# An eight-core audio tower: weights and first attention units loaded a stage ahead, and the residual row kept in SBUF

### Which function is being tuned?

```python
h = _L0_tok_ref(x, ...)                                   # two-tap conv gates, linear scan over time
h = h + _L0_attn_ref(_layernorm(h, axis=-1), ...)         # 8 heads of 16, softmax
h = h + _L0_ffn_ref(_layernorm(h, axis=-1), ...)          # 4 experts, see below
h = h + _L1_attn_ref(_layernorm(h, axis=-1), ...)         # retention with a decay matrix
h = h + _L1_ffn_ref(_layernorm(h, axis=-1), ...)          # depthwise conv, then top-16 attention
# one expert:
h = _ln(jax.nn.relu(x @ ew1 + eb1) @ ew2 + eb2, eg, ebeta)
qkv = h @ aiw + aib                                       # 16 heads of 16, softmax attention
h = o @ aow + aob
hf = _lstm_dir(h, wif, whf, bf)                           # forward LSTM, 749 steps
hb = _lstm_dir(h[:, ::-1], wibk, whbk, bbk)[:, ::-1]      # backward LSTM
...                                                       # two gates, decoder, layer norm
```

### What was edited?

Every stage's weights, and those biases that go with them, get SBUF tiles that outlive the stage before; that earlier stage issues the loads (`later`). h and n stay in SBUF from tok to encode and from decode to norm4; only norm1 still stores them, for decode, and that store is waited for in the LSTM. encode runs the experts in the order 2, 3, 0, 1 and keeps the last two in SBUF for the projection. The projection stage issues the attention's first units itself (unit 0 of the experts while the fourth expert is computed, units 1 and 2 behind it). From unit 9 of the experts' attention on, each unit also issues one load for xw; xw holds the weights of two experts early, loads the others in its first trip, and writes the first 8 steps of the LSTM's input into SBUF as well. In the LSTM the rescaling of history moves from GpSimd to ScalarE; the last 16 rows are split over three engines (5, 6, 5). In decode, scratch tiles share the space of the LSTM's weights.

```diff
+ENC_ORDER = (2, 3, 0, 1)
+LATER_UNIT = 9
+SUM_STORES = 16 * 2 * QUAD
+FIRST = 8
...
                 sp.dma_start(x_sb[:, b], x[:, b]).then_inc(x_loaded[b], 16)
-            for b in range(B):
-                sp.wait_ge(step, 4 * b + 4)
-                sp.dma_start(h_out[:, b], h_sb[:, b % 2]).then_inc(stored[b % 2], 16)
-            sp.wait_ge(stored[0], 16)
+            for load in later:
+                load(sp)
...
-            for b, (lo, hi) in enumerate(pieces):
-                sp.dma_start(h_sb[:, b], h_in[:, 0, lo:hi]).then_inc(loaded[b], 16)
-                if o_in is not None:
-                    sp.dma_start(o_sb[:, b], o_in[0][:, lo:hi]).then_inc(loaded[b], 16)
-                    sp.dma_start(sum_sb[:, b], sum_in[0][:, lo:hi]).then_inc(loaded[b], 16)
-            for b, (lo, hi) in enumerate(pieces):
-                new = fresh(b)
-                if h_out is not None:
+            for b, (lo, hi) in enumerate(pieces if o_in is not None else ()):
+                sp.dma_start(o_sb[:, b, 0:hi - lo], o_in[0][:, lo:hi]).then_inc(loaded[b], 16)
+                sp.dma_start(sum_sb[:, b, 0:hi - lo], sum_in[0][:, lo:hi]).then_inc(loaded[b], 16)
+            if stores is not None:
+                for b, (lo, hi) in enumerate(pieces):
                     sp.wait_ge(h_done, b + 1)
-                    sp.dma_start(h_out[:, 0, lo + new:hi], h_sb[:, b, new:]).then_inc(h_stored, 16)
-                if norm:
+                    sp.dma_start(stores.h_dram[:, 0, lo:hi], h_of(b)).then_inc(stores.h_stored, 16)
                     sp.wait_ge(ready, b + 1)
-                    sp.dma_start(n_out[:, 0, lo + new:hi], y_sb[:, b] if conv else n_sb[:, b, 1 + new:width + 1]).then_inc(n_stored, 16)
-            if h_out is not None:
-                sp.wait_ge(h_stored, 16 * N)
-            if norm:
-                sp.wait_ge(n_stored, 16 * N)
-            if pick is not None:
-                for n, (dst, src) in enumerate(((n_half, own[:, 0]), (h_half, own[:, 1]))):
-                    sp.wait_ge(own_done, 2 * n + 2)
-                    sp.dma_start(dst, src).then_inc(own_stored, 16)
-                sp.wait_ge(own_stored, 32)
+                    sp.dma_start(stores.n_dram[:, 0, lo:hi], n_of(b)).then_inc(stores.n_stored, 16)
+            if final is not None:
+                sp.wait_ge(h_done, 1)
+                sp.dma_start(final[:, 0], h_of(0)).then_inc(final_stored, 16)
+                sp.wait_ge(final_stored, 16)
...
+                if e == 2:
+                    ahead.wait_stored(sp, 1)
+                    ahead.put_unit(sp, 0, 0)
+            if experts == 1:
+                ahead.wait_parts(sp, 1)
+                ahead.put_parts(sp, 0, 0)
+                ahead.wait_values(sp, 1)
+                ahead.put_values(sp, 0, 0)
+            else:
+                for k in range(1, ahead.depth - 1):
+                    ahead.put_unit(sp, k, k)
...
-            for k in range(AHEAD - 1):
-                put_unit(sp, k, k)
+            ahead.wait_stored(sp, ahead.experts)
...
+                if 0 <= u - LATER_UNIT < len(later):
+                    if u == LATER_UNIT:
+                        for each in stored:
+                            sp.wait_ge(each, STORES * (LATER_UNIT - 1) // 2)
+                    later[u - LATER_UNIT](sp)
...
+                if i >= 2 and i - 2 < len(later):
+                    if i == 2:
+                        residual.wait(sp)
+                    later[i - 2](sp)
+                for d in range(D if i else 0):
...
-                if n >= 2 and j2 >= KEEP and g2 == 3:
-                    i, row = divmod(j2 - 2, KEEP)
-                    if i >= 1 and row < 4 * E:
-                        if row == 0:
-                            for g in range(GROUPS):
-                                pool.wait_ge(z_done[g], KEEP * i + 1)
-                                pool.wait_ge(now_done[g], KEEP * i)
-                        keep(i - 1, *divmod(row, 2 * E))
             for g in range(GROUPS):
-                pool.wait_ge(z_done[g], T)
                 pool.wait_ge(now_done[g], T)
-            for row in range(4 * E):
-                keep(T // KEEP - 1, *divmod(row, 2 * E))
+            for row in LAST_ROWS[2]:
+                there, inv = piece(T // KEEP - 1, *divmod(row, 2 * E))
+                nc.gpsimd.tensor_scalar(there, there, inv, None, ALU.mult).then_inc(kept, 1)
...
+                    i, row = divmod(j - 1, KEEP)
+                    if g == 3 and i >= 1 and row < 4 * E:
+                        if row == 0:
+                            for each in now_done:
+                                act.wait_ge(each, KEEP * i)
+                        there, inv = piece(i - 1, *divmod(row, 2 * E))
+                        nc.scalar.activation(there, there, ACT.Copy, scale=inv).then_inc(kept, 1)
...
+class NormEarly:
+
+
+    def __init__(self, nc, ctx, sems, name, w_o, cols, side="left", pick=None):
+        sb, sem = early_tools(nc, ctx, sems, name, side)
+        self.w_sb, self.col_sb = sb("w", [P, P]), sb("cols", [P, 5])
+        self.w_loaded = sem("w_loaded")
+        if pick is not None:
+            self.pick_sb = sb("pick", [P, 2])
+
+        def load(sp):
+            if pick is not None:
+                sp.dma_start(self.pick_sb[:], pick).then_inc(self.w_loaded, 16)
+            else:
+                sp.dma_start(self.w_sb[:], w_o).then_inc(self.w_loaded, 16)
+            sp.dma_start(self.col_sb[:], cols).then_inc(self.w_loaded, 16)
+        self.loads = [load]
+
+
...
+    def put_unit(self, sp, k, u):
+        self.put_parts(sp, k, u)
+        self.put_values(sp, k, u)
...
+        self.loads = [put_o, put_small] + [put_wi(e, d) for e in range(EARLY) for d in range(2)]
...
-    stage_tok(nc, a["x"], a["w_tok"], a["b_tok"], h0)
-    stage_norm(nc, "norm0", h0, n0)
-    o0 = attention("att0", as_source(n0), a["w_qkv0"], a["cols_qkv0"], a["bv0"], 1, 8, 1.0 / 4.0)
-    stage_norm(nc, "norm1", h0, n1, *by_batch(o0), a["wo0"], a["cols_o0"], h1)
...
+        with ExitStack() as front:
+            row = lambda name: front.enter_context(nc.sbuf_tensor(name, [P, T], F32))
+            h_row, n_row = row("h_row"), row("n_row")
+            project0 = ProjectEarly(nc, front, lasting, "att0p", 1, 8, a["w_qkv0"], a["cols_qkv0"], a["bv0"])
+            norm1 = NormEarly(nc, front, lasting, "norm1", a["wo0"], a["cols_o0"])
+            encode = EncodeEarly(nc, front, lasting, a["enc_w1"], a["enc_w2"], a["cols_enc"])
+            stage_tok(nc, a["x"], a["w_tok"], a["b_tok"], h_row[:], project0.loads + norm1.loads + encode.loads)
+            stage_norm(nc, "norm0", h_row[:], n_row[:])
+            o0 = attention("att0", as_source(n_row[:]), project0)
+            stage_norm(nc, "norm1", h_row[:], n_row[:], *by_batch(o0), norm1, stores=residual)
+            stage_encode(nc, n_row[:], encode, enc, encoded, project.loads)
...
+            oe, se, early = expert_attention("atte", enc, encoded, project, early_of, sums_stored, spare)
+            stage_lstm_inputs(nc, early, *by_expert((oe, se)), sums_stored, a["attn_out_w"], (a["wi_f"], a["wi_b"]), xw, a["wh"],
+                              w_mv, half_scale, w_inv, xw_first, xw_stored)
...
+        stage_lstm(nc, w_mv, half_scale, w_inv, xw, xw_first, xw_stored, hist, residual, decode.loads)
+
+        last = lambda name, shape: late.enter_context(nc.sbuf_tensor(name, shape, F32, side="right"))
+        h_last, n_last, own = last("h_last", [P, T]), last("n_last", [P, T]), last("own", [P, 2, TH])
+        retention = RetentionEarly(nc, late, lasting, (a["w_q1"], a["w_k1"], a["w_v1"]), a["decay"], "right")
+        norm3 = NormEarly(nc, late, lasting, "norm3", None, a["cols_o1"], "right", a["pick"])
+        project1 = ProjectEarly(nc, late, lasting, "att1p", 1, 8, a["w_qkv1"], a["cols_qkv1"], a["bv1"], "right")
+        norm4 = NormEarly(nc, late, lasting, "norm4", a["wo1"], a["cols_o1"], "right")
+        stage_decode(nc, hist, spare, decode, n1, h1, h_last[:],
+                     retention.loads + norm3.loads + project1.loads + norm4.loads)
+        recurrent.close()
...
-    stage_norm(nc, "norm2", h2, n2)
-    stage_retention(nc, n2, h2, a["w_q1"], a["w_k1"], a["w_v1"], a["decay"], h3)
-    stage_norm(nc, "norm3", h3, n3, cols=a["cols_o1"], conv=True, pick=a["pick"], n_half=n_own, h_half=h_own)
-    o1 = attention("att1", as_source(n3), a["w_qkv1"], a["cols_qkv1"], a["bv1"], 1, 8, float(P) ** -0.5, own=n_own)
-    stage_norm(nc, "norm4", h_own.rearrange("p (b t) -> p b t", b=B), None, *by_batch(o1), a["wo1"], a["cols_o1"], out)
+        decode = DecodeEarly(nc, recurrent, lasting, n1, a["sig_w1"], a["sig_w2"], a["tan_w1"], a["tan_w2"], a["dec_w1"],
+                             a["dec_w2"], a["router_w"], a["cols_dec"])
+        stage_lstm(nc, w_mv, half_scale, w_inv, xw, xw_first, xw_stored, hist, residual, decode.loads)
+
```

(141 more changed lines are left out.)

494 lines of the change are left out of this document (257 added, 237 removed).

### Where does the old version spend its time?

How to read it: one execution, slowest core, us unless ns; L and a number is a source line. 1 busy time by engine, 2 the same in 40 slices (tenths; PEclk the granted TensorE clock), 3 DMA queues, 4 the chain that set the end, 5 groups by cost and what they waited for, 6 DMA issues and landing times. The chain is left out here.

```text
span 4289.5 us, 260315 instructions; the slowest of 8 cores (4256.4 to 4289.5 us)
## 1 busy us (share of the span) xinstructions
PE 3768.4 (88%) x108952; PEld 3190.9 (74%) x108952; DVE 3460.8 (81%) x19186; ACT 1658.9 (39%) x7046; POOL 1740.7 (41%) x9142
## 2 busy tenths in 40 slices
PE   3556599978999999999999999999999999979635
PEld 1234244448989999999999999999999999975313
DVE  3334588846299999999999999999999999974337
ACT  1332266757733333333333333333333333323215
POOL 0000000000056666666666666666666666650003
PEclk6778699989999999999999999999999999989756
DMA  2128444427400000000000000000000000011020
GB/s 57 36 67 178 81 69 73 75 77 247 157 9 16 8 8 9 15 8 8 16 8 8 8 16 8 8 8 16 8 8 8 15 8 8 7 45 35 28 62 12
DMA packets 146233, 165.08 MB, mean 38 GB/s; under 512 B 22026, under 2 KB 131730, under 8 KB 144786
## 3 DMA queue, kind: packets, MB, share of 16 engines
q1 hardware_dynamic: 144658, 152.37, 14.6%
q0 software_dynamic: 1152, 8.39, 0.6%
HBM read 103.05 MB, written 57.43 MB: 37 GB/s over the span
## 5 line engine op out<-in xcount | busy, mean ns | idle before, releaser
L2058 PE MATMUL lstm_z_ps<-lstm_w_mv,lstm_h_st 128*32 128x256 f16 x47936 | 1831.9, 273 | 6.6 <-POOL lstm_h_st L2090 6.2
L2049 PE MATMUL lstm_z_ps<-lstm_w_mv,lstm_h_st 128*32 128x256 f16 x47936 | 1830.5, 273 | 6.0 <-DVE lstm_gates L2141 6.0
L2146 DVE STREAM_TRANSPOSE lstm_zt<-lstm_z_ps 128x256 f32<-128x256 f32 x2996 | 1347.6, 450 | 57.8 <-PE lstm_z_ps L2058 27.8
L2058 PEld LDWEIGHTS lstm_z_ps<-lstm_w_mv,lstm_h_st 128*32 128x32 f16 x47936 | 1268.2, 97 | 72.3 <-POOL lstm_h_st L2090 47.6
L2132 ACT ACTIVATE lstm_gates<-lstm_z 128x16 f32<-128x16 f32 x2996 | 649.7, 217 | 1723.4 <-DVE lstm_z L2153 1723.4
L2049 PEld LDWEIGHTS lstm_z_ps<-lstm_w_mv,lstm_h_st 128*32 128x32 f16 x47936 | 1228.9, 96 | 87.7 <-DVE lstm_gates L2141 6.3
L2090 POOL TENSOR_TENSOR lstm_h_st<-lstm_hist,lstm_h_st 128x4 f16<-128x4 f32 x2992 | 656.1, 219 | 602.6 <-DVE lstm_prod L2160 574.4
L2085 POOL TENSOR_TENSOR lstm_hist<-lstm_o_scaled,lstm_tc 128x4 f32<-128x4 f32 x2996 | 608.0, 203 | 380.9 <-issue 6.6
L2153 DVE TENSOR_REDUCE lstm_z<-lstm_zt 128x16 f32<-128x48 f32 x2996 | 643.9, 215 | 0.2
L2079 POOL COPY lstm_zt<-lstm_xw 128x16 f32<-128x16 f32 x2996 | 594.1, 198 | 108.4 <-DMA lstm_xw<-scratch_xw 108.1
L2136 ACT ACTIVATE lstm_tc<-lstm_gates 128x4 f32<-128x4 f32 x2996 | 567.4, 189 | 0.3 <-DVE lstm_gates L2164 0.3
(11 more groups left out here) (227 smaller groups left out, 2503.3 us busy)
## 6 DMA issues: line engine op xcount, KB each, us to landing
lstm_xw<-scratch_xw SPq DMA_DIRECT2D x60, 384.0 KB, 3.7
scratch_xw<-xw_x SPq DMA_DIRECT2D x24, 748.0 KB, 3.6
atte_q<-scratch_atte_q SPq DMA_DIRECT2D x96, 93.6 KB
atte_k<-scratch_atte_k SPq DMA_DIRECT2D x96, 93.6 KB
xw_raw<-in_wh POOLq DMA_DIRECT2D x8, 1024.0 KB, 9.0
scratch_xw<-xw_x SPq DMA_DIRECT2D x8, 752.0 KB, 5.0
scratch_atte_v<-attep_v SPq DMA_DIRECT2D x20, 256.0 KB, 9.6
atte_v<-scratch_atte_v SPq DMA_DIRECT2D x16, 320.0 KB
```

The costliest lines, as they stand in the source:

```text
L2049: mm = nc.tensor.matmul(z_ps[g][32 * tile:32 * tile + 32, 0:GATE_COLS * 32], hi_alone(g, s, k), w_mv[:, d, own.start + s, k, tile, 1], sta ...
L2058: mm = nc.tensor.matmul(z_ps[g][32 * tile:32 * tile + 32, 0:GATE_COLS * 32], lo_then_hi(g, s, k), w_mv[:, d, own.start + s, k, tile, 0], s ...
L2146: nc.vector.transpose(zt[:, g, j % 2, :, 0:PARTS_IN * SLOT], z_ps[g][:, 0:GATE_COLS * 32]).then_inc(turned[g], 1)
```

### What were the times without the change?

| what | us |
|---|---|
| three timed runs | 4283.23, 4392.46 (median), 4431.15 |
| profiled execution, its own time | 4291.3 |
| its span on the slowest core (core 5); all cores | 4289.5; 4256.4 to 4289.5 |
| PE busy, DVE busy | 3768.4 (88%), 3460.8 (81%) |
| PE's idle time that ended with a DMA, all lines summed | 337.8 |
| of that, at borders between stages | 295.8 |

### Did it help?

New time over old: 0.9589, so faster.

The kernel got faster: the ratio of the new time to the old is 0.9589, 95% interval 0.9552 to 0.9626. Over all ten executions of each the medians are 4118.75 us (4102.34 to 4253.57) and 4411.79 us (4283.23 to 4443.94); both hold executions in which some cores were granted a lower clock, and without those the medians are 4104.7 and 4284.7 us, 180 us apart. The profiled execution took 4109.83 us (before 4291.3) and its slowest core, core 1, spans 4108.1 us. On that same core the kernel before spans 4288.0 us.

A forecast was written before the change was run, and what follows sets the result against it. The prediction took the LSTM, two thirds of the time, as PE-bound and unchanged, with savings from PE's waits at stage borders: 6 + 15 + 15 + 15 + 17 + 11 + 57 = 136 us, giving about 4150 us, between 4105 and 4225.

The forecast's parts named there:

- the LSTM's tail: End of the LSTM: 16 rescalings in a row, 9 us, split over three engines take about 3, saving 6 us.
- encode to projection: Border between encode and the experts' projection: with source and weights in SBUF, PE starts some 3 us after, saving 15 us.
- ahead of the experts' attention: PE's 52.5 us wait there: projection's tail and three units' issue; two units still issue before the barrier; 15 us saved.
- ahead of the LSTM inputs: PE's 22.9 us wait before the LSTM inputs shrinks by perhaps 15 us, since a reciprocal stays in front.
- the three borders where the residual row alone was reloaded ahead of a norm: Three residual loads of a norm, 32.5 us of waiting, give 17 us together.
- LSTM's tail and decode together: Two terms: 6 us from splitting the LSTM's last 16 rescalings, and 11 us from decode's wait of 19.1 us.
- all the rest: Remaining borders (small projections, small attentions, norm1 and encode, retention, LSTM's start): 5 to 12 us each, about 57 together.
- the terms at the two small ones: Borders at the two small attentions, counted among the remaining borders at 5 to 12 us saved each.
- the inner steps should cost what they cost before: LSTM loop: its work is left alone, PE 999.6 of 1000 us busy, ScalarE only 354, so no change in step time.
- only borders were summed: The forecast's 136 us came from stage borders and the LSTM's tail; no term covered the insides of other stages.
- The rival way to a slow result: 96 rescalings on ScalarE each stall the LSTM loop 1 us or more; with row maxima delayed, near 4310; slower: chance 0.02.
- The feared delay of the row maxima: Experts' attention: large loads in SyncE's one queue hold up row maxima; with ScalarE stalls, eats 136 us, ending near 4310.

### Why the time fell by more than predicted

The prediction expected 136 us less, 4150 with a range from 4105; the time came out at 4104.7, 180 us less than before and just under that range.

*Where most of the gain lies was named rightly.* The prediction said: at the stage borders, where PE (TensorE) waited for a store, a barrier and a load. PE's idle time between stages fell from 300.9 to 168.5 us, 132.4 of the 180 us. The prediction had 136 for borders and the LSTM's tail, so that this sum is right within 4 us. What it put at nothing is the rest: the insides of the stages, which gave 17 us in the LSTM and 34 in the others, 51 together. The terms came out at 15.4 for encode to projection (15 expected), 19.9 ahead of the experts' attention (15), 12.6 ahead of the LSTM inputs (15), 16.6 for the three borders where the residual row alone was reloaded ahead of a norm (17), 10.0 for LSTM's tail and decode together (17) and 57.9 for all the rest (57).

*What makes up the 132 us was only half understood, and that its sum fits is in part luck.* Three parts of it were undone one at a time:

- Early weights: with each stage loading its own weights again, the borders take 43.9 us more, and decode 4.
- A part that the prediction had not seen: the change also splits the transfer of the values' last tile, 109 rows, into 96 and 13 rows. With this split alone undone the borders take 31.6 us more, and PE idles 5 to 10 us longer within the experts' projection; about 40 us in all, nearly as much as the early weights. With the first units loaded late the split is worth as much at the borders, 32.4 us (169.1 with it, 201.5 without). While that store ran in the kernel before, every engine idled; in the last 9 us the DMA share was 0.06 to 0.07, one engine of 16, at 19 to 22 GB/s. The page "DMA: Bandwidth & Descriptors" of the Trainium skill, section "Why a DMA increments its semaphore by 16 and not by 1", says that a transfer uses the largest number of engines up to 16 that divides the slowest dimension of both its sides. By that rule 96 rows go over 16 engines and 109, a prime number, over one. The trace agrees: the share for 109 rows is 1/16, and the borders shrank with the split.
- First units loaded ahead: with them loaded only in the attention stage the borders take 0.6 us more, nothing. The prediction gave this part most of 15 us at the experts' attention and of the terms at the two small ones. These three borders did shrink, by 19.9, 8.0 and 11.1 us, but the split of the 109 rows did the larger part: undone alone it gives back 23.3, 3.4 and 4.8 us, while the early units undone alone give back 1.1 and 2.0 at the two small ones and nothing at the experts'. So the 15 us for the experts' attention came near by luck. The wait only changed its name: SyncE issues units 1 and 2 before the barrier, and PE waited 33.2 us at the barrier where it would have waited 29.1 for the load.

The rest, 132.4 less 43.9, 31.6 and 0.6, is 56 us, if the parts add up. The row kept in SBUF, encode's last two outputs kept there, the LSTM's first steps and its split tail remain for it. Three borders ahead of a norm that loads no weights support the row: they fell from 12.4 to 6.6 us behind the token mixer, from 11.5 to 7.1 behind decode and from 8.4 to 2.0 behind retention, and all three stayed there with the weights late. But no run undid these parts, so how the 56 us divide among them is argued, not shown.

*The first step that failed: "the inner steps should cost what they cost before".* The LSTM fell from 2651.4 to 2634.4 us. The prediction took PE's 999.6 us busy of 1000 for a full loop and looked at ScalarE, which had room for the rescalings, and not at GpSimd, which was rid of them. Yet PE was busy in all 1000 us after the change too, with 36540 matmuls in place of 36310: the busy share hid a wait. With the 96 rescalings back on GpSimd the LSTM took 2651.3 us. The LSTM's state h goes to PE in a high and a low part, and GpSimd writes the low one. In GpSimd's queue it came behind an operation of 564 ns: steps with a rescaling took 3.66 us in place of 3.505. PE's weight loads waited 47.7 us for that part before, 23.6 after and 49.2 with the rescalings back (core 1). With the same rescaling in quarters (384 operations of 364 ns, 140 us of work in place of 54) the 749 steps took 2629 us, as short as on ScalarE. So it is the length of one operation in that queue, not the sum of GpSimd's work. The rival way to a slow result, 96 rescalings that stall the loop from ScalarE, did not come: steps with and without them take 3.505.

*The second step that failed: only borders were summed.* The insides of the other stages stood in no term and gave 34 us: 13.8 in the experts' projection, 11.1 in the LSTM inputs, 3.9 in decode, 3.7 in the experts' attention and 1.5 in the others. The projection's part goes back when the 109 rows are whole again (88.8 us, of which some 5 are PE's lower clock in that run), decode's when the weights are late (186.2 us). That of the LSTM inputs is idle time of PE, which fell from 22.0 to 11.4 us within the stage, while PE was busy for 192 us in both kernels (core 1). The idle time stayed short with the weights late (9.0), the units late (7.7) and the 109 rows whole (7.8), if at a lower clock than before, so none of these three seems to be behind it; which part of the change gives it stays open. The granted clock moved that stage between 203 and 226 us among kernels whose code for it is the same, so that its whole time says little.

*The feared delay of the row maxima did not come.* The prediction feared that the loads for the LSTM inputs, put into SyncE's queue during the experts' attention, would hold them up. PE waited 27.2 us for the row maxima after and 31.6 before.

### What carries over to other kernels?

Before weighing a prefetch, look at how each small transfer spreads: a tile with an awkward number of rows, here 109, can be the one everybody waits for, and splitting it into 96 and 13 gave here nearly as much as all the early weights. A prefetch issued ahead of a barrier by the engine that must also reach that barrier can merely rename the wait, as it did here. And when work moves off an engine, ask what stood behind it in that engine's queue, not only whether the new engine has room. An engine that is busy all the time can still be kept waiting; count what it gets through.

### What did the runs show of the hardware?

- A store of 109 rows of 4 x 512 bytes ran at 19 to 22 GB/s and a DMA share of 0.06 to 0.07. With the rows whole, the six issues behind it took SyncE 13.9 us, in place of 2.8 with the rows split.
- On GpSimd a row of 107 columns took 564 ns and one of 27 columns 364 ns: a quarter of the work cost two thirds of the time. The row of 107 took 372 ns on ScalarE and 279 to 288 on VectorE.
- The granted clock in one PE-bound stage was 0.96 in one profile and 0.83 in others of the same code, and its 1152 matmuls were busy for 191.6 and 218.7 us. It stood at 0.50, the 1.2 GHz level, in the border before the experts' attention of the kernel before, when PE had been idle for over 20 us.
